# A transformer block on eight cores: the engines' orders planned with other numbers, and four moves with them

### What is the reference?

```python
h = layernorm(x) * (1 + ca) + sa                      # modulation from silu(c) @ wmod
q, k, v = heads(h @ Wq.T), heads(h @ Wk.T), heads(h @ Wv.T)
q, k = rope(q), rope(k)
x = x + ga * (softmax(q @ k.T * scale + causal) @ v) @ Wo.T
h = layernorm(x) * (1 + cb) + sb
xa = (layernorm(h) * ln_scale + ln_bias) @ attn_w.T + attn_b + h
eo = gelu(xa @ w1[e] + b1[e]) @ w2[e] + b2[e]         # e by the row's place
x = x + gb * gelu(eo @ next_w.T + next_b)
```

### What was edited?

The plan gets other durations (a load of keys takes 2200 ns of the queue and lands 2900 ns later, instead of 1700 and 2300) and other biases; projections are put first up to chunk 2 instead of 8; rotations go to GpSimd from chunk 4 (was 7), cuts from chunk 2 (was 4). ScalarE, not SyncE, issues the spread of the maxima. Each expert's weights have a place of their own, and are loaded when the buffers of probabilities there are given up: expert 1 after values step 100, expert 0 after step 146 (before: both after step 174). `keep_warm` has a threshold of 450 ns of planned idle time, and accumulates into the values' bank. That bank can be taken from the pairs before the first turn. The queries have a semaphore for each quad.

```diff
-MORE_UNTIL = 174
+MORE_UNTIL, REST_UNTIL = 146, 100
...
-DMA_RATE, DMA_NS, KEYS_NS = 0.25, 2300, 1700
-YIELDS = {"most_a": 221.8, "exp": 802.7, "moments": 1062.8, "std": 100, "normalise": 300, "x": 1500, "queries": -3000}
+DMA_NS, KEYS_NS, KEYS_LAND_NS, ISSUE_NS = 2300, 2200, 2900, 250
+YIELDS = {"most_a": 1397.1, "exp": 1988.5, "moments": 963.9, "std": 100, "normalise": 300, "x": 1500, "queries": -3000}
+ALONE_FROM = 5
 FED, FEED_TASK = 2, 5
-FED_BIAS = 24595.5
+FED_BIAS, FIRST_FEED_BIAS = 12675.6, 16069.7
-ROTATE_POOL, CUT_POOL = 7, 4
-WARM_NS, WARM_FROM, WARM_LEFT = 110, 1 << 30, 300
-PACE = 169.5
-SCORE_BIAS, MOST_BIAS, SMALL_BIAS, FEED_BIAS = -4374.1, -4603.1, -7277.3, 25139.4
-TR_BIAS, SPREAD_BIAS, V_BIAS = -12405.9, -23031.5, 14281.2
-EARLY_BIAS, LATE_BIAS, LATE_STEP, EARLY = -100000.0, -1939.5, -5172.6, 8
+ROTATE_POOL, CUT_POOL = 4, 2
+WARM_NS, WARM_FROM, WARM_LEFT = 110, 450, 220
+PACE = 189.3
+SCORE_BIAS, MOST_BIAS, SMALL_BIAS, FEED_BIAS = -3731.2, -3813.9, -8246.5, 16069.7
+TR_BIAS, SPREAD_BIAS, V_BIAS = -16815.1, -30527.2, 20060.4
+EARLY_BIAS, LATE_BIAS, LATE_STEP, EARLY = -100000.0, -9287.9, -4034.2, 2
-VALUES_BIAS, VALUES_STEP, VALUES_AGAIN = 35012.2, 21.9, -2471.2
-SCORE_KEYS, MOST_KEYS, NEAR = 4, 3, 5
+VALUES_BIAS, VALUES_STEP, VALUES_AGAIN = 32923.9, 272.6, -3294.8
+SCORE_KEYS, MOST_KEYS, NEAR = 4, 5, 8
...
+                    if fourth and number >= ALONE_FROM and free[PAIRS] is not None:
+                        fourth, alone_reader, small, small_reader = False, reader[PAIRS], free[PAIRS], reader[PAIRS]
+                        pv_reader, alone_at = alone_reader, number
...
-                def load_experts():
-                    sp.wait_ge(pv_done, MORE_UNTIL)
-                    for e in range(EXPERTS):
-                        sp.dma_start(w1_f[:, e, :, :], w1[e].rearrange("(h p) n -> p h n", p=P)).then_inc(experts_in, 16)
-                        sp.dma_start(w2_f[:, e, :, :], w2[e].rearrange("(k p) n -> p k n", p=P)).then_inc(experts_in, 16)
+                def load_expert(e):
+                    sp.wait_ge(pv_done, (MORE_UNTIL, REST_UNTIL)[e])
+                    sp.dma_start(w1_f[e], w1[e].rearrange("(h p) n -> p h n", p=P)).then_inc(experts_in[e], 16)
+                    sp.dma_start(w2_f[e], w2[e].rearrange("(k p) n -> p k n", p=P)).then_inc(experts_in[e], 16)
...
+                warmed = []
+
                 def keep_warm(count):
 
+                    if count and not warmed:
+                        warmed.append(True)
+                        banks_read(ALONE_READER)
                     for _ in range(count):
                         nc.tensor.matmul(pv[:, CW - BLOCK:CW], id_r[row_tile(0), 0, :], unit_mask_r[row_tile(0), 0, :],
-                                         start=True, stop=True, skip_group_check=True)
+                                         start=False, stop=True, skip_group_check=True)
...
                 def take_turned(n):
+
                     act.wait_ge(turn_done, n + 1)
                     after(act, rows_in[n % 2], SPREADS * (n // 2))
                     nc.scalar.activation(m_rows[:, n % 2, :], small[0:NMROWS, 0:HW], ACT.Copy).then_inc(act_done, 1)
+                    act.wait_ge(act_done, ACT_AT["turn_a", n])
+                    g, h = TASKS[n]
+                    for r in range(RTILES):
+                        act.dma_start(q_all[r * RT + KROWS:r * RT + ROWS, g, :, h * HW:(h + 1) * HW].bitcast(F32),
+                                      m_rows[r * MCOLS:(r + 1) * MCOLS, n % 2, :].unsqueeze(1)
+                                      .broadcast_to([MCOLS, JP, HW])).then_inc(rows_in[n % 2], 16)
```

More of the change, by code:

```diff
@@ L190, in kinds @@
         "x": (chunks, lambda c: 2100, lambda c: [("tr", c - 3)] if c > 2 else []),
-        "spread": (tasks, lambda n: 300, lambda n: [("turn_a", n)]),
         "feed_in": ([0], lambda c: 4300, lambda c: [("v", CHUNKS - 1), ("low_store", CHUNKS - 1)]),
-        "experts": ([0], lambda c: 16800, lambda c: [("values", MORE_UNTIL - 1)]),
+        "experts": (range(EXPERTS), lambda e: 8400, lambda e: [("values", (MORE_UNTIL, REST_UNTIL)[e] - 1)]),
         "out": (slots, lambda c: 500, lambda c: [("gate", c)]),
@@ L204, in kinds @@
         "mod_a": ([0], lambda c: act_ns(2 * CW), lambda c: [("modrows", 0)]),
-        "turn_a": (tasks, lambda n: 360, lambda n: [("turn", n)] + ([("spread", n - 2)] if n > 1 else [])),
+        "turn_a": (tasks, lambda n: 360 + ISSUE_NS, lambda n: [("turn", n)] + ([("spread", n - 2)] if n > 1 else [])),
         "exp": (range(len(STEPS)), lambda s: 112 + JH * (HW - step_from(s)) / 1.13, lambda s: [("score", s)]),
@@ L261, in small, with feed @@
         return SMALL_BIAS
-    def feed(c):
-        return FEED_BIAS
+    def feed(f):
+        return FIRST_FEED_BIAS if f in FEED_SLOTS[:FED] else FEED_BIAS
     return {
@@ L288, in pe_kinds @@
         "at": (slots, "full", lambda f: 1000, lambda f: [("x3T_a", f)], ("DVE", "xa"), feed),
-        "hid": (parts, "full", lambda p: 8 * 240, lambda p: [("xa", p[0]), ("experts", 0), ("score", feed_after(p[0]))],
+        "hid": (parts, "full", lambda p: 8 * 240, lambda p: [("xa", p[0]), ("experts", p[0] % EXPERTS), ("score", feed_after(p[0]))],
                 ("ACT", "hid_a"), lambda p: (FED_BIAS if p[0] in FEED_SLOTS[:FED] else 20000) + 5000 * FEED_SLOTS.index(p[0])),
@@ L300, in plan @@
     engine_of = {name: engine for engine, table in others.items() for name in table}
-    engine_of.update({name: "PE" for name in tensor}, keys="DMA", early="DMA", late="DMA")
+    engine_of.update({name: "PE" for name in tensor}, keys="DMA", early="DMA", late="DMA", spread="DMA")
     reads = {entry[4]: name for name, entry in tensor.items() if entry[4]}
@@ L313, in plan @@
     score_loads = [k for k, load in enumerate(LOADS) if load[2] == "score"]
+    alone_reader, alone_at = None, len(UNITS)
     mode, fourth, done_at, functions = "full", True, 0.0, "exp"
@@ L325, in all_ready, with places_for @@
         return last
-    def more_probs(s):
-        return s < MORE_UNTIL and all(op in end for op in (("v", CHUNKS - 1), ("qk", CHUNKS - 1), ("v_a", CHUNKS - 1), ("low_store", CHUNKS - 1)))
+    def places_for(s):
+        projected = all(op in end for op in (("v", CHUNKS - 1), ("qk", CHUNKS - 1), ("v_a", CHUNKS - 1), ("low_store", CHUNKS - 1)))
+        most = MORE_PROBS // EXPERTS
+        return [p for p in range(PROBS + MORE_PROBS)
+                if p < PROBS or projected and s < (MORE_UNTIL, REST_UNTIL)[(p - PROBS) // most]]
     def prob_for(s):
-        known = [(prob_free[p], p) for p in range(PROBS + MORE_PROBS * more_probs(s)) if prob_free[p] is not None]
+        known = [(prob_free[p], p) for p in places_for(s) if prob_free[p] is not None]
         return min(known) if known else None
@@ L403, in plan @@
                 begins = max(begins, free[pair])
-            if name == "score" and number - heads["values"] >= PROBS + MORE_PROBS * more_probs(number):
+            if name == "score" and number - heads["values"] >= len(places_for(number)):
                 continue
@@ L428, in plan @@
                         fourth, small_reader = False, reader[PAIRS]
-                        pv_reader = reader[PAIRS]
+                        pv_reader = alone_reader = reader[PAIRS]
                     orders["PE"].append((name, number, None, small_reader))
@@ L458, in plan @@
             clock["DMA"] = begins + KEYS_NS
-            end["keys", k] = clock["DMA"] + DMA_NS
+            end["keys", k] = clock["DMA"] + KEYS_LAND_NS
             orders["DMA"].append(("keys", k))
@@ L469, in plan @@
         orders[engine].append((name, number))
+        if name == "turn_a":
+            end["spread", number] = clock[engine] + DMA_NS
         if name == "exp":
@@ L484, in plan @@
         raise ValueError(f"the plan stops: {unfinished}, {heads}")
-    return orders, prob_at, keys_at, done_at, end, idle
-ORDERS, PROB_AT, KEYS_AT, PLANNED, ENDS, IDLE = plan()
+    return orders, prob_at, keys_at, done_at, end, idle, (alone_at, alone_reader)
+ORDERS, PROB_AT, KEYS_AT, PLANNED, ENDS, IDLE, (ALONE_AT, ALONE_READER) = plan()
 PE_ORDER, ACT_ORDER, DVE_ORDER, POOL_ORDER = (ORDERS[engine] for engine in ("PE", "ACT", "DVE", "POOL"))
@@ L499, in warm @@
             counts[kind, number] = int((IDLE[kind, number] - WARM_LEFT) // WARM_NS)
-        alone = alone or kind == "turn"
+        alone = alone or kind == "turn" or (kind, number) == ("most", ALONE_AT)
         if kind == "values":
@@ L616, in build @@
         xs, hT, qk, rest = cut_from(wide, (XRING, TILES, D), (2, HALF, CW), (2, 2, CW), (2, CW))
-        w1_f, w2_f = cut_from(wide, (EXPERTS, HALF, HID), (EXPERTS, HK, D))
+        one = MORE_PROBS // EXPERTS * JH * HW
+        w1_f, w2_f = zip(*(cut_from(wide[:, e * one:(e + 1) * one], (HALF, HID), (HK, D)) for e in range(EXPERTS)))
         w_q, w_k, w_v, rot, high_f, angles_f, spread_f = cut_from(
@@ L661, in build @@
         x_in = [sem(f"x_in{r}") for r in range(XRING)]
```

(19 more changed lines are left out.)

### Where does the old version spend its time?

The page is one execution under the profiler, slowest core; times in us unless marked ns, Lnnn a source line. Parts: engine busy times, 40 slices in busy tenths (PEclk is TensorE's granted clock), DMA queues, the critical chain, the costliest instruction groups (busy, mean ns, idle before and its releaser), DMA issues.

```text
span 412.3 us, 9235 instructions; the slowest of 8 cores (397.3 to 412.3 us)
## 1 busy us (share of the span) xinstructions
PE 378.0 (92%) x3565; PEld 236.6 (57%) x3570; DVE 268.4 (65%) x369; ACT 241.6 (59%) x351; POOL 57.9 (14%) x101
## 2 busy tenths in 40 slices
PE   0689999788999799899999999999999999998995
PEld 0537566365545356435565456555654566588994
DVE  2339486997569655878989988989897032332323
ACT  1556864466365542046776776777588895953331
POOL 0333088245320000000000000000000001210100
PEclk9999999999969955559999999999999999999999
DMA  6996798684355854155545784797523300740000
GB/s 168 315 150 180 184 282 272 197 212 125 97 141 132 200 133 114 40 147 140 146 123 167 194 201 129 184 183 174 140 78 84 111 18 2 270 141 2 13 14 25
DMA packets 37170, 57.99 MB, mean 141 GB/s; under 512 B 7140, under 2 KB 17412, under 8 KB 37128
## 3 DMA queue, kind: packets, MB, share of 16 engines
q1 hardware_dynamic: 33960, 54.26, 49.4%
q10 hardware_dynamic: 3168, 3.15, 3.5%
HBM read 47.00 MB, written 9.96 MB: 138 GB/s over the span
## 4 chain that ended last, share of the span: by engine, by line
PE 70%; DVE 11%; ACT 6%; DMA 5%; POOL 3%; issue 2%; SPq 2%; ACTq 0%; DVEq 0%; POOLq 0%
PE banks L947 19%; PE banks L924 15%; PE banks L902 11%; PE banks L869 7%; DVE mx L1280 6%; DMA k_all<-keys_scratch 4%; PE banks L991 4%; PE banks L1001 3%; ACT wide L1073 2%; DMA wide<-in_x 2%; PE banks L888 2%; PE banks L930 2%; PE banks L907 1%; POOL late L1425 1%; SPq L536 1%
## 5 line engine op out<-in xcount | busy, mean ns | idle before, releaser
L1280 DVE TENSOR_REDUCE mx<-banks 128x2 f32<-128x1024 f32 x160 | 190.5, 1223 | 50.5 <-PE banks L907 25.9
L1155 ACT ACTIVATE prob_first<-banks 128x1024 f32<-128x1024 f32 (+1 forms) x102 | 83.0, 844 | 42.3 <-PE banks L924 33.7
L1155 ACT ACTIVATE wide<-banks 128x1024 f32<-128x1024 f32 (+3 forms) x90 | 77.5, 889 | 28.2 <-PE banks L924 22.6
L924 PE MATMUL banks<-q_all,k_all 52*128 52x256 f32 (+3 forms) x768 | 88.9, 321 | 1.8 <-DVE mx L1280 0.7
L924 PEld LDWEIGHTS banks<-q_all,k_all 52*128 52x128 f32 x768 | 62.4, 200 | 47.2 <-DVE mx L1280 26.5
L902 PE MATMUL banks<-k_all,q_all 48*128 48x512 f32 x320 | 81.3, 510 | 8.5 <-DVE mx L1280 4.8
L902 PEld LDWEIGHTS banks<-k_all,q_all 48*128 48x128 f32 x320 | 33.0, 204 | 36.4 <-issue 10.1
L947 PE MATMUL banks<-prob_first,v_all 128*17 128x256 f32 (+3 forms) x816 | 53.4, 362 | 0.0
L947 PE MATMUL banks<-wide,v_all 128*17 128x256 f32 (+3 forms) x720 | 48.0, 363 | 0.0
L869 PE MATMUL banks<-wide,late 128*128 128x512 f32 x72 | 35.0, 632 | 4.8 <-ACT wide L1087 4.8
L1458 POOL CAST nm_p<-nm 128x8 fp32r<-128x8 f32 x8 | 1.5, 191 | 216.6 <-DVE nm L1288 216.6
(11 more groups left out here) (97 smaller groups left out, 335.8 us busy)
## 6 DMA issues: line engine op xcount, KB each, us to landing
k_all<-keys_scratch SPq DMA_DIRECT2D x160, 128.0 KB, 2.9
k_all<-keys_scratch SPq DMA_DIRECT2D x160, 64.0 KB, 2.8
keys_scratch<-late SPq DMA_DIRECT2D x16, 512.0 KB, 4.8
wide<-in_w SPq DMA_DIRECT2D x4, 1024.0 KB, 9.5
wide<-in_x ACTq DMA_DIRECT2D x6, 512.0 KB, 9.8
wide<-in_x SPq DMA_DIRECT2D x3, 512.0 KB, 10.3
prob_first<-in_wmod SPq DMA_DIRECT2D x1, 1024.0 KB, 12.7
queries_scratch<-late SPq DMA_DIRECT2D x2, 512.0 KB, 8.5
```

Source lines behind the costliest of these rows:

```text
L924: mm = nc.tensor.matmul(by_head(s)[:, r, b, q0:HW], keys_of_load(k)[row_tile(r, ROWS), b, at:at + P], q_all[row_tile(r, ROWS), g, b, h * H ...
L1155: nc.scalar.activation(prob_of(s)[:, :, :, q0:HW], by_head(s)[:, :, :, q0:HW], ACT.Exp, scale=float(HD) ** -0.5).then_inc(act_done, 1)
L1280: nc.vector.tensor_reduce(mx[:, n, t, :, b, kc:kc + 1].rearrange("p r o -> p (r o)"), banks_of("most", i).rearrange("p (r c) -> p r c", r= ...
```

### How long did it take before?

| what | before |
|---|---|
| time, median of 2 runs | 419.43 us (416.21 to 422.64) |
| the profiled execution's own time | 414.16 us |
| its span, slowest core (core 2) | 412.3 us |
| spans of the eight cores | 397.3 to 412.3 us |
| PE busy | 378.0 us (92%) |
| PE weight loads busy | 236.6 us (57%) |
| DVE busy | 268.4 us (65%) |
| ACT busy | 241.6 us (59%) |
| POOL busy | 57.9 us (14%) |
| HBM traffic | 138 GB/s over the span |
| chain that ended last | PE 70%, DVE 11%, ACT 6%, DMA 5% |

### Faster or slower?

Change in run time: +3.0%.

| | before | after |
|---|---|---|
| median | 419.21 us (10 runs, 414.40 to 432.83) | 431.15 us (11 runs, 426.99 to 470.71) |
| ratio | | 1.0304, 95% interval 1.0230 to 1.0379 |

The kernel became 3% slower. The page of the changed kernel, slowest core: span, busy times, clock in 40 slices, shares of the chain that ended last by engine and by line, the reductions of the maxima, and the filling products (line 1019).

The account below looks back on a forecast made before the run. Between the projections and about 300 us TensorE and its granted clock bound the kernel. 414.2 us profiled, minus 20, minus about 2, plus 5, plus 3: about 400, stated as 401 us because other executions ran longer; range 391 to 413.

Parts of the forecast that it names:

- A low clock costs about 0.4 us per microsecond, and filling products prevent it.: Projections to about 300 us: each microsecond at 1.2 GHz costs 0.4 us; small products fill planned waits over 450 ns.
- The term of minus 20 us for core 2's low clock: Core 2, about 52 us at the low clock before: filling TensorE's waits was to save 20 us.
- The 5 us that the sum kept for one surviving low stretch: Plus 5 us for one low-clock stretch expected to remain, such as core 6 had before.
- About two microseconds of key wait: Attention part: earlier key loads were to remove about 2 us; the longest single wait was 2.4 us.
- Fewer rotations and cuts on VectorE help where it limits: Stretch where VectorE, reducing maxima, is busy 9.95 of 10 us: three rotations and two cuts go to GpSimd; no separate term.
- ScalarE's extra issuing is cheap: Same VectorE-bound stretch: ScalarE, busy only 1.65 of 10 us, was to issue at little cost; no term.
- Three microseconds for products where the wait doesn't come, and for fewer buffers: Plus 3 us for filling products without their wait and fewer buffers of probabilities after step 100.
- The strongest way to the other side: New order starves TensorE at unforeseen, unfilled moments; low stretches on every core; slowest about 430 us; chance of slower 0.08.

Follow-up runs that it names:

- GpSimd's share alone: Kernel before plus the moves, no filling products, but rotations go to GpSimd from chunk 4 and cuts from chunk 2, planned anew: 448.18 us against 420.60.
- the late projections alone: Kernel before plus the moves, no filling products, but projections first up to chunk 2 only, then the new late biases, planned anew: 457.56 us against 420.60.
- the moves: Kernel before with ScalarE issuing spreads, two places for experts' weights, a semaphore per query quad, early landing of key loads; no filling products: 429.36 us against 420.60.

### Why was the prediction wrong?

The forecast was 401 us, with 391 to 413 as the range; measured were 431.15 us, 3% slower than before. The main cause is the new order of the work ahead of the third task's maxima. On core 0, at an equal mean clock (0.973 and 0.971), they were complete 17.8 us later, and the core ended 14.0 us later. With the order of before kept up to that point and the new plan, products and ScalarE's spreads left behind it, they were complete 13.3 us earlier again on core 0, and the kernel took 423.0 us against 422.7 (the lowest times are 416.3 and 410.2). The filling products are not what makes them late: the last of these maxima was taken at 160 to 172 us in the order of before, with products or without, and at 170 to 189 us in the new order, with or without.

- **A low clock costs about 0.4 us per microsecond, and filling products prevent it.** Half right. The price fits a core that it was not worked out from (core 5 before, 411.3 us at 0.942, is 14.0 us longer than core 6 with some 34 us more at the low level). In the wait for the third task's maxima core 0's clock rose from 0.50 to 1.00, with 59 products in it. The page "TensorE: Matmul & The Clock Gate" of the Trainium skill ("What's actually happening") says that the throttled state is the default and activity releases it; the clock in this wait agrees. With all 190 products taken out the lowest time was 433.1 us instead of 427.0, with clocks of 0.90 to 0.95. So they are worth some 6 us by the lowest times. But ahead of the third task's maxima they gave nothing: on core 0 these were complete at 176.8 us without them and at 175.1 with them.
- **The term of minus 20 us for core 2's low clock.** This is a step that failed: it took the low stretches of the old order as the ones that the new order would have. The new order made its own: 0.66 from 60 to 80 us and 0.61 from 134 to 144 on core 0, of which the old one had neither. Up to the third task's maxima core 0's clock is 0.93 instead of 0.99, from there on 1.00 instead of 0.96. The mean did not change, and the low clock moved ahead of these maxima. The 5 us that the sum kept for one surviving low stretch were too few as well: about 24 us at the low level there, at 0.4 us each, are an estimated 10.
- **About two microseconds of key wait.** Right on core 2, where TensorE's wait of 2.4 us for a load of keys is gone; on core 0 it is 1.4 us instead of 1.3.
- **Fewer rotations and cuts on VectorE help where it limits.** This step failed, and the sum had no term for what it might cost. VectorE lost 5.6 us of work but had fewer maxima to take: from 60 to 80 us GpSimd was busy 17.54 of 20 us, with rotations, cuts and then 11 us of gates. At 62 to 65 us TensorE stood 3.06 us behind ScalarE, which stood 4.07 behind GpSimd. The projections put off came in one block, and from 100 to 124 us VectorE was busy 9.95 us instead of 17.60. Late maxima are not made up: once scores wait for the third task's, VectorE reduces 10.00 of 10 us, at 1.22 us each.
- **ScalarE's extra issuing is cheap.** Failed as a statement, though not the cause here. It was priced in a stretch where ScalarE stood idle. In the orders of before, the two issues of each spread held ScalarE's next work for 1.98 us instead of 0.41, the clock fell (medians of the two dies 0.938 and 0.939 instead of 0.963 and 0.967), and the kernel lost 2.1% (429.4 against 420.6; with SyncE issuing again 0.9994). In the new orders SyncE brought nothing back (432.7 against 416.7).
- **Three microseconds for products where the wait doesn't come, and for fewer buffers.** The mechanism was there, but the term was far too small. On core 0 fifteen products took 3.40 us in one place alone, ahead of a turning whose input was ready at 67.2 us. Ahead of the third task's maxima the products are 23.0 us of TensorE's busy time on core 0, only 8.2 of them in the wait for these maxima, and they are 5% of core 2's chain that ended last, some 22 us. At nearly one clock, a core took 413.7 us without them (0.946) and another 424.6 with them (0.949). What the fewer buffers cost was not measured by itself.
- **The strongest way to the other side** was put at 430 us: an order that starves TensorE at moments the plan doesn't foresee, unfilled, with low stretches on every core. Its time was right. The starving was right, and without the products the low clock is what came: 0.90 to 0.95 on all eight cores. With them the moments were not unfilled; the time went into the products and into low stretches ahead of the third task's maxima, while the mean clock of core 0 stayed. That the number agrees is in part luck.

The chains behind GpSimd's share and the fifteen products, on core 0 after: ScalarE (start us, us, idle before),

```profile
...
63.11 1.06 ACT L1113 ACTIVATE late<-late 128x1024 fp32r<-128x1024 f32 x1 [4.07 <-POOL late L1437]
...
65.14 2.07 ACT L1078 ACTIVATE wide<-wide,shift,rstd 128x256 f32<-128x256 f32 x4
```

and TensorE:

```profile
...
65.13 0.80 PE L902 MATMUL banks<-k_all,q_all 48*128 48x512 f32 x2 [3.06 <-ACT v_all L1129]
...
68.66 3.40 PE L1019 MATMUL banks<-unit_mask_r,id_r 64*128 64x256 f32 x15
71.99 1.97 PE L858 MATMUL banks<-id_f,wide 128*128 128x128 f32 x8
...
```

The 3.06 us wait is for the copy that follows ScalarE's at 63.11 us; the turning at 71.99 us reads what ScalarE had normalised by 67.21.

What stays open: which number of the first part does it. GpSimd's share alone and the late projections alone each delayed the third task's maxima (by 6.1 us and some 20 us, by the medians of the cores), but each in a plan not fitted to it. The early taking of a bank pair for the small products was not tried alone, and neither was the rest of the new plan without the moves.

### What carries over to other kernels?

When a list scheduler's numbers change, compare the two orders at the event that starts the long bound stretch (here the 52nd reduction), not by the clock or the waits of the old trace: those belong to the old order. An equal mean clock does not mean that the clock costs the same: look at where its low stretches lie. Filling products take TensorE's time wherever the planned wait doesn't come, so count them on the chain that ends last against what the clock gives back. Work moved off an engine gains only if that engine still has something to do in that stretch; look at what the engine that takes it over holds up. The issue of a DMA on a compute engine is priced by the gap in that engine's next work, and that gap by who waits for it.

### What did the runs show of the hardware?

- One issue of a spread took ScalarE 0.65 us, two of them and the wait ahead 1.98 us from copy to next work. The page "DMA: Bandwidth & Descriptors" of the Trainium skill ("Issuing engines are not separate DMA queues") says that issuing on several engines at once saves only the sequencer's time to initiate, usually small beside the DMA. Here that time, taken from ScalarE, cost 2.1% in one order (429.4 us against 420.6) and nothing that shows in another (432.7 with SyncE issuing, 431.2 with ScalarE).
- A filling product of 256 columns paces at 0.12 us at the high clock (seven in 1.00 us, the last 0.28) and at 0.21 us at the low one (fifteen in 3.40 us, the last about 0.4), against 110 ns in the plan.
